# First layer of a graph network: positions found group by group during the first scatter, logits carried in the record, maximum and sum as scans

### What does this kernel compute?

```python
xh = (x @ W).reshape(num_nodes, HEADS, OUT_CH)            # 8 heads of 32
eh = (hyperedge_attr @ W).reshape(num_edges, HEADS, OUT_CH)
alpha = jnp.sum(jnp.concatenate([xh[node], eh[edge]], axis=-1) * att, axis=-1)
alpha = jax.nn.leaky_relu(alpha, 0.2)
amax = jax.ops.segment_max(alpha, node, num_segments=num_nodes)
alpha = jnp.exp(alpha - amax[node])
alpha = alpha / (jax.ops.segment_sum(alpha, node, num_segments=num_nodes)[node] + EPS)
out_e = jax.ops.segment_sum(Binv[edge][:, None, None] * alpha[:, :, None] * xh[node], edge, num_segments=num_edges)
out_n = jax.ops.segment_sum(Dinv[node][:, None, None] * alpha[:, :, None] * out_e[edge], node, num_segments=num_nodes)
```

### What does the change do?

Both classes of ranking by tiles (`Ranks`) go, and so do `Scatter`, `segment_max`, `segment_softmax` and `scale_rows`. In their place:

- The logits of nodes and of hyperedges come from two projections by `W` times `att`, 8 columns wide, ahead of everything else.
- `EdgeStream` takes the edges in 104 turns of 8 groups of 128. A first round counts. A second finds each edge's position by source node (a full sort, not by tile), its position in the hyperedge order, and the hyperedge's 8 logits by one-hot products; it writes a record of 12 numbers, which GpSimd scatters to `by_src` turn by turn. Another 49 issues write each node's logits to the slot of its first edge.
- `EdgeSoftmax` loads the table with 896 consecutive slots to a partition, so that maximum and sum over a node's edges are scans along the free dimension, forward and backward, with a fix across partitions by transposes. The probabilities are divided out there.
- `by_step` transposes the fields to the layout that the later passes use (128 edges of a step across partitions).
- The scatter to `by_dst` (896 issues) begins in `EdgeSoftmax` and goes on beside `by_step`, the projection of the nodes, and the GAT ranking, which is moved behind it.

The diff, cut to its core (names of the blocks' engines: `pool` GpSimd, `dve` VectorE, `pe` TensorE, `act` ScalarE):

```diff
-class Ranks:
...
-def rank_edges(k, *args):
...
-class Scatter:
...
+class EdgeStream:
...
+        pool.iota(self.step_i[:, :], [[1, STEPS]], base=0, channel_multiplier=0).then_inc(self.made, 1)
+        for t in range(TURNS):
+            b = t % 2
+            pool.wait_ge(self.ready, t + 1)
+            for g in range(GROUPS if t < TURNS - 1 else LAST):
+                pool.indirect_dma_start(
...
+    def make_hot(self, dve, t, b):
+        def same(out, src, width):
+            return dve.tensor_tensor(
+                out[b][:, :, :], self.iota16[:, 0:width].unsqueeze(1).to_broadcast([P, GROUPS, width]),
+                src[:, bass.ds(t * GROUPS, GROUPS)].unsqueeze(2).to_broadcast([P, GROUPS, width]), ALU.is_equal)
+        same(self.hot_local, self.keys.local16, P)
+        same(self.hot_tile, self.keys.tile16, NJ)
+        return same(self.hot_chunk, self.keys.chunk16, MJ)
+    def make_rows(self, dve, i, b):
+        t = i * 2 + b
+        dve.tensor_tensor(self.hot_want[b][:, :, :], self.iota16[:, 0:MJ].unsqueeze(1).to_broadcast([P, GROUPS, MJ]),
+                          self.keys.want16[:, bass.ds(t * GROUPS, GROUPS)].unsqueeze(2).to_broadcast([P, GROUPS, MJ]),
+                          ALU.is_equal)
+        dve.wait_ge(self.rows_ok[b], i * 32 + 32)
+        for to, of in ((self.local_hot[b], self.row_src[b]), (self.hyper_hot[b], self.row_dst[b])):
+            ins = dve.tensor_scalar(to[:, :, :], of[:, :, :], self.part_f[:, :], None, ALU.is_equal)
+        return ins
...
+        def count(i, last):
+            for b in (0, 1):
+                if not is_first(i):
+                    dve.wait_ge(self.counted, i * 2 + (b - 1))
+                self.make_hot(dve, i * 2 + b, b).then_inc(self.hot, 1)
...
+        def rest(t, b):
+            dve.wait_ge(self.coarse, t + 1)
+            dve.tensor_tensor(self.run_lo[b][:, :, :], self.run, self.run_hi[b][:, :, :],
+                              ALU.subtract).then_inc(self.fine, 1)
+        def record(i, b):
+            t = i * 2 + b
+            rec, slot = self.rec[b], self.slot[b]
+            at = bass.ds(t * GROUPS, GROUPS)
+            dve.wait_ge(self.lined, t + 1)
+            link(dve.tensor_tensor(self.line[:, :, :], self.line_before, self.line_run[:, :, :], ALU.add))
+            dve.tensor_tensor(self.line_run[:, :, :], self.line_run[:, :, :], self.line_all, ALU.add)
+            link(dve.tensor_tensor(self.line[:, :, :], self.line[:, :, :], self.hot_chunk[b][:, :, :], ALU.mult))
+            dve.sem_inc(self.line_taken, 1)
+            if not is_first(i):
+                dve.wait_ge(self.stored[b], i * (GROUPS * 16))
+            dve.tensor_copy(rec[:, :, 0:3], self.keys.packed[:, at, :])
+            dve.tensor_reduce(rec[:, :, 3], self.line[:, :, :], AX.X, ALU.add)
+            dve.wait_ge(self.placed, t + 1)
+            link(dve.tensor_tensor(self.picked[:, :, :], self.found, self.hot_tile[b][:, :, :], ALU.mult))
+            dve.sem_inc(self.taken, 1)
+            link(dve.tensor_reduce(self.place[:, :], self.picked[:, :, :], AX.X, ALU.add))
+            dve.wait_ge(self.sided, t + 1)
+            link(dve.tensor_tensor(
+                self.side[:, :, :, :],
+                self.ps_side[:, :, 0:MJ * H0].rearrange("p g (c h) -> p g h c", h=H0),
+                self.hot_want[b][:, :, :].unsqueeze(2).to_broadcast([P, GROUPS, H0, MJ]), ALU.mult))
+            dve.sem_inc(self.side_taken, 1)
+            dve.tensor_reduce(rec[:, :, 4:REC], self.side[:, :, :, :], AX.X, ALU.add)
+            link(dve.scalar_tensor_tensor(self.place[:, :], self.keys.outside[:, at], NOWHERE, self.place[:, :],
+                                          ALU.mult, ALU.add))
+            link(dve.tensor_copy(slot[:, :], self.place[:, :]))
+            dve.sem_inc(self.ready, 1)
+        rest(0, 0)
+        def body(i, last):
+            for b in (0, 1):
+                if not (last and b == 1):
+                    rest(i * 2 + (b + 1), 1 - b)
+                record(i, b)
+                if not last:
+                    self.make_hot(dve, i * 2 + (b + 2), b)
+                    self.make_rows(dve, i + 1, b).then_inc(self.hot, 1)
+        turns(dve, TURNS // 2, body, link, 14, tail=True)
...
+        def update(b, alone=True):
+            if alone:
+                pe.matmul(self.run, k.ident16[:, :], self.run_hi[b][:, :, :], start=True, stop=False)
+                pe.matmul(self.run, k.ident16[:, :], self.run_lo[b][:, :, :], start=False, stop=False)
+            for g in range(GROUPS):
+                ins = pe.matmul(self.run[:, g, :], self.hot_local[b][:, g, :], self.hot_tile[b][:, g, :],
+                                start=False, stop=alone and g == GROUPS - 1)
+            return ins
+        def equals(b):
+            for c in (0, 1):
+                some = slice(c * 4, c * 4 + 4)
+                pe.matmul(self.ps_equal[:, some, :], k.ident16[:, :], self.later16[:, :, :], start=True, stop=False)
+                for g in range(c * 4, c * 4 + 4):
+                    ins = pe.matmul(self.ps_equal[:, g, :], self.local_hot[b][:, g, :], self.local_hot[b][:, g, :],
+                                    start=False, stop=g % 4 == 3)
+            ins.then_inc(self.equal, 1)
...
+        def body(i, last):
+            for b in (0, 1):
+                t = i * 2 + b
+                reached(pe, self.line_taken, i * 2 + b)
+                pe.matmul(self.line_before, self.before16[:, :], self.hot_chunk[b][:, :, :], start=True, stop=True)
+                pe.matmul(self.line_all, self.ones16[:, :], self.hot_chunk[b][:, :, :], start=True,
+                          stop=True).then_inc(self.lined, 1)
+                pe.wait_ge(self.fine, i * 2 + (b + 1))
+                update(b).then_inc(self.updated, 1)
+                reached(pe, self.taken, i * 2 + b)
+                pe.wait_ge(self.earlier, i * 2 + (b + 1))
+                for g in range(GROUPS):
+                    own = self.local_hot[b][:, g, :]
+                    for n in range(3):
+                        pe.matmul(self.found[:, g, :], own, self.first_parts[:, g, n, :], start=n == 0, stop=False)
+                    for part in (self.run_hi[b], self.run_lo[b]):
+                        pe.matmul(self.found[:, g, :], own, part[:, g, :], start=False, stop=False)
+                    ins = pe.matmul(self.found[:, g, :], self.before_me[b][:, g, :], self.hot_tile[b][:, g, :],
+                                    start=False, stop=True)
+                ins.then_inc(self.placed, 1)
+                reached(pe, self.side_taken, i * 2 + b)
+                for g in range(GROUPS):
+                    for n in range(3):
+                        ins = pe.matmul(self.ps_side[:, g, 0:MJ * H0], self.hyper_hot[b][:, g, :],
+                                        self.hyper_parts[:, :, n, :], start=n == 0, stop=n == 2)
+                ins.then_inc(self.sided, 1)
+                if not (last and b == 1):
+                    pe.wait_ge(self.hot, i * 2 + (TURNS + 2 + b))
+                    equals(1 - b)
...
+        def coarse(b):
+            act.copy(self.run_hi[b][:, :, :], self.run).then_inc(self.coarse, 1)
+        def mask(t, b):
+            act.wait_ge(self.equal, t + 1)
+            act.activation(self.before_me[b][:, :, :], self.ps_equal[:, :, :], ACT.Relu).then_inc(self.earlier, 1)
...
+class EdgeSoftmax:
...
+        link(dve.scalar_tensor_tensor(work[:, :], self.keep[0][:, :], float(STEPS), column[:, :], ALU.mult, ALU.add))
+        link(dve.tensor_reduce(self.limit[:, 0:1], work[:, :], AX.X, ALU.min))
...
+        def scan_both(into, gates, start, join, last):
+            for h in range(H0):
+                dve.tensor_tensor_scan(into[:, :, h], gates[0][:, :], value[:, :, h], start, join, last)
+                link(dve.tensor_tensor_scan(mirrored(self.back[h % 2][:, :]), mirrored(gates[1][:, :]),
+                                            mirrored(value[:, :, h]), start, join, last))
+                dve.tensor_copy(self.tail[:, 0, h:h + 1], into[:, STEPS - 1, h:h + 1])
+                link(dve.tensor_copy(self.tail[:, 1, h:h + 1], self.back[h % 2][:, 0:1]))
...
+        scan_both(most, self.reset, NEVER, ALU.add, ALU.max)
+        self.cross(dve, link, 1, True, True)
+        for h in range(H0):
+            for n in (0, 1):
+                ins = link(dve.scalar_tensor_tensor(most[:, :, h], self.hide[n][:, :], self.carry[:, n, h:h + 1],
+                                                    most[:, :, h], ALU.add, ALU.max))
+        for n in range(PIECES):
+            at = slice(n * P, (n + 1) * P)
+            dve.tensor_tensor(value[:, at, :], value[:, at, :], most[:, at, :], ALU.subtract).then_inc(self.shifted, 1)
+        self.slots(dve, link)
+        dve.wait_ge(self.exped, PIECES)
+        scan_both(most, self.keep, 0.0, ALU.mult, ALU.add)
+        self.cross(dve, link, 2, True, False)
+        for h in range(H0):
+            for n in (0, 1):
```

(244 more changed lines are left out.)

853 lines of the change are left out of this document (437 added, 416 removed).

### Where does the old version spend its time?

One profiled execution on the slowest core, in us unless ns is written; L12 is line 12 of the kernel. 1 busy time (PEld: TensorE's weight loads), 2 busy tenths in 40 slices (PEclk: granted clock), 3 DMA queues, 4 the chain that ended last, 5 costly groups with the idle time before them and its releaser, 6 DMA issues. The chain is left out here.

```text
span 11732.5 us, 138476 instructions
## 1 busy us (share of the span) xinstructions
PE 6154.9 (52%) x35503; PEld 4566.2 (39%) x35798; DVE 5977.4 (51%) x13582; ACT 1471.9 (13%) x3185; POOL 7829.5 (67%) x7933
## 2 busy tenths in 40 slices
PE   0146652777788201555544554899825555387600
PEld 0045541555588200333333333555414443354400
DVE  7864442999866202666656665233216666222114
ACT  0023320222222000000000000233210000122100
POOL 0388856766577774777777773777747776377773
PEclk9987776999855555777767776999967777698855
DMA  1000011000000002222222222100013333122213
GB/s 58 8 3 2 2 30 26 8 8 8 6 1 1 1 1 83 89 90 90 88 86 90 90 90 42 31 1 1 1 30 100 100 99 89 38 47 45 44 19 116
DMA packets 396491, 516.99 MB, mean 44 GB/s; under 512 B 174748, under 2 KB 306881, under 8 KB 394930
## 3 DMA queue, kind: packets, MB, share of 16 engines
q0 software_dynamic: 277440, 367.82, 13.6%
q1 hardware_dynamic: 86998, 115.49, 2.9%
q10 hardware_dynamic: 31900, 32.09, 0.8%
HBM read 430.60 MB, written 87.17 MB: 44 GB/s over the span
## 5 line engine op out<-in xcount | busy, mean ns | idle before, releaser
L1157 PE MATMUL ps_sum<-msg,hot 128*128 128x256 f32 (+1 forms) x3456 | 1285.4, 551 | 1998.7 <-DVE msg L1118 729.8
L1157 PEld LDWEIGHTS ps_sum<-msg,hot 128*128 128x128 f32 x3456 | 980.2, 291 | 2303.5 <-issue 784.5
L716 POOL DMA_INDIRECT by_src<-fields,slot_src x850 | 1104.2, 1299 | 440.1 <-issue 341.7
L716 POOL DMA_INDIRECT by_gat<-g_fields,slot_gat x1024 | 1005.0, 981 | 491.3 <-issue 323.7
L2271 POOL DMA_INDIRECT rows<-gat_table,from_i x1024 | 1004.5, 981 | 351.2 <-issue 311.7
L741 POOL DMA_INDIRECT rows<-node_h,from_src x848 | 965.6, 1139 | 394.0 <-issue 272.6
L741 POOL DMA_INDIRECT rows<-hyper_out,to_hyper x880 | 993.3, 1129 | 320.5 <-issue 281.7
L741 POOL DMA_INDIRECT rows<-node_h,to_dst x880 | 873.7, 993 | 395.0 <-issue 281.3
L832 DVE TENSOR_REDUCE most<-ps_max 128x8 f32<-128x1024 f32 x880 | 1064.1, 1215 | 114.6 <-PE ps_max L878 114.2
L1131 DVE TENSOR_TENSOR acc<-acc,ps_sum 128x128 f32 x3520 | 876.1, 286 | 458.2 <-PE ps_sum L1157 434.8
L693 POOL DMA_INDIRECT by_dst<-record,where x880 | 863.8, 982 | 343.8 <-issue 242.2
(11 more groups left out here) (437 smaller groups left out, 11762.5 us busy)
## 6 DMA issues: line engine op xcount, KB each, us to landing
expert_y<-y_rows ACTq DMA_DIRECT2D x28, 896.0 KB, 4.1
y<-expert_y SPq DMA_DIRECT2D x28, 896.0 KB, 12.9
node_h<-rows SPq DMA_DIRECT2D x21, 896.0 KB, 4.1
by_gat<-g_fields,slot_gat POOLq DMA_INDIRECT x1024, 2.1
rows<-gat_table,from_i POOLq DMA_INDIRECT x1024
rows<-hyper_a,to_hyper POOLq DMA_INDIRECT x880, 2.3
by_dst<-record,where POOLq DMA_INDIRECT x880
rows<-hyper_out,to_hyper POOLq DMA_INDIRECT x880, 2.7
```

What stands on the lines that cost most here:

```text
L716: pool.indirect_dma_start(out=self.out, out_offset=bass.IndirectOffsetOnAxis(ap=self.slot[:, at:at + 1], axis=0), in_=self.fields[:, at, : ...
L1157: pe.matmul(ps[u][:, 0:width], hot[h][:, u, :], msg[h][:, u, 0:width], start=True, stop=True).then_inc(summed, 1)
```

### How long did it take before?

| | |
|---|---|
| median of three runs | 11762.52 us (11756.98 to 11763.9) |
| profiled execution | 11734.64 us, its span 11732.5 us |
| busy: POOL (GpSimd) | 7829.5 us, 67% of the span |
| busy: PE (TensorE) | 6154.9 us, 52% |
| busy: DVE (VectorE) | 5977.4 us, 51% |
| busy: ACT (ScalarE) | 1471.9 us, 13% |
| granted TensorE clock, mean | 0.753 |

### Faster or slower?

Change in run time: -9.8%.

The changed kernel takes 10600.81 us (median of four runs, 10597.21 to 10603.98) against 11759.75 us before: 1159 us less, a ratio of 0.9016 with a 95% interval of 0.900 to 0.9032.

What follows compares the result with a forecast made beforehand. No single engine bounded the replaced stretch; in the new one GpSimd's issues would bound the positions. Its blocks summed to about 3690 against 4533 us, some 840 less, perhaps 10 less behind: 10910 us, range 10720 to 11150.

Steps and rivals of the forecast that it cites:

- The order of the blocks and their limits: Stretch up to the hyperedge table's load: serial blocks, GpSimd bounding positions, VectorE the softmax, GAT ranking hiding 624 scatters.
- 183 issues in 300 us, 1.64 each, so 1440 us: Position stage: 830 issues and 49 for the nodes, priced from GpSimd's issues beside the old GAT ranking.
- The new turn hides behind GpSimd: Position stage: a turn's work, with twice VectorE's of the GAT turn, takes some 10 us against GpSimd's 13 to 14.
- hand-overs that add up to 23: Position turns not overlapping: TensorE, ScalarE, VectorE hand-overs reach 23 us a turn, adding about 1000, time 11900; slower 0.05.
- Projections, norm and keys: Start of the new stretch, after blank tables: two narrow projections, norm and key loading take 210 us.
- Node projection with 192 issues of the second scatter: Block ahead of the moved GAT ranking: projecting the nodes with 192 scatters beside it takes 290 us.
- Counting and its sums: First round over the edges: 104 turns at about 1.6 us, with the sums behind it 200 us.
- Softmax with its first scatters and the transposing: After positions: VectorE's scans 84 us, with the rest about 280; 65 until first scatters end; transposing fields 52.
- GAT ranking: Last large block before the hyperedge table's load: again 1100 us, hiding 624 scatters (1020 us).
- The sums behind it: Part of the kernel after the replaced stretch: changes little, perhaps 10 us less.

### Why was the prediction right in its direction and wrong in its size?

The forecast was 10910 us with a range of 10720 to 11150; the kernel takes 10601. The order of the blocks and their limits were as forecast (they are serial, the stage that finds the positions is bound by GpSimd's issues, and the GAT ranking hides most of the second scatter), and the largest term was mis-sized.

**The main cause of the outcome.** The attention's passes over the table were replaced by shorter blocks, and the second scatter (the indirect DMA issues that write the hyperedge table), which had stood on the path by itself, now runs beside a block with another limit. It takes both: with the whole scatter put into a block of its own, and nothing else changed, the new kernel took 11478.0 us in one run, so 877 of the 1159 us are gone; with the scatter uncovered, the shorter blocks leave a gain of 282.

In the kernel before, the 880 issues began with the pass of the sum, whose arithmetic ended 610 us before the next block could begin; without that scatter the kernel before took 11156.8 us in one run, 594 less. In the kernel after, the probabilities are ready ahead of the GAT ranking, and 624 of 896 issues run beside that ranking, which takes 1105 us with them and 1102 without. (The ranking had covered 650 of the 850 issues of the first scatter before; these now go out while the positions are found.)

The 877 us are not the worth of the move, since in the kernel before the scatter had run for 699 us beside the arithmetic of the pass of the sum. Counted from the kernel before, an estimate from the traces is this. In the new kernel the scatter still holds up the path by some 210 us (the node projection takes 255 us with 192 issues and 74 without, the transposing 46 and 20, the GAT ranking 3 more) in place of 594, which is some 380 us. The other 760 of the 1143 us by which the hyperedge table is loaded earlier are the blocks themselves: rankings by tile, the passes of maximum and sum and the scaling (411, 1255, 1309 with the scatter, and 87 us) went, and counting, positions with the first scatter, scans and transposing (228, 1212, 391) came, beside smaller moves. The new kernel without its second scatter was not run, so this split is worked out and not measured.

**The term that failed: "183 issues in 300 us, 1.64 each, so 1440 us" for the positions.** The stage took 1212 us. That it would be bound by GpSimd's issues was right, but the price was read from issues of 125 rows, and the new ones have 128. The description of the kernel before gives 128 rows to one issue of the first scatter; in fact its 106,250 edges lay as 125 x 850 and went out in 850 issues. The median issue took 1195 ns with 125 rows and 972 with 128. With 125 rows put into the new stage it took 1190, the stage 1389 us and the kernel 10772.8; with 128 rows in the old one it took 972 (and that kernel 11705.9 us, 45 less, in one run). So 177 of the 228 us are the row count. The other 51 are what is left between 1389 and 1440: the 49 issues that write the nodes' logits have 128 rows in any case, and issues were lengthened less by what ran beside them (mean 1.285 us, against 244.37 / 183 = 1.335 in the stretch that the price came from); this is worked out, and no run took it apart.

**The new turn hides behind GpSimd: right, with more room than forecast.** The forecast was some 10 us of work in a turn of 13 to 14, and its strongest way to a slower kernel was hand-overs that add up to 23. The turn takes 11.65 us, of which VectorE waits 3.9 for the scatter of two turns earlier to land and is busy for 7.0. So the work and the hand-overs of all engines fit into 11.65 us; how short the turn would be without that wait was not measured, since TensorE works during it too.

**Smaller terms.** Projections, norm and keys: 210 forecast, 160 measured. Node projection with 192 issues of the second scatter: 290 and 255. That is about 1.5 us an issue, where the issues took 0.97 and a pause of 0.31, 1.28 together. Counting and its sums: 200 and 228. Softmax with its first scatters and the transposing: 397 and 391. GAT ranking: 1100 and 1105. Together these make up the other 70 us or so by which the changed part came out shorter than forecast. The sums behind it were to shrink by 10 us and the rest grew by 13.

### What carries over to other kernels?

Where a scatter that GpSimd issues is as long as a pass, look for a block with another limit that needs none of its results, and reorder the program so that the scatter's input is ready ahead of that block: here 624 issues beside such a block cost it 3 us, and the kernel with its scatter in a block of its own takes 877 us more. Before a price per issue is taken over from one stage to another, compare the minimum and median of its issues with those of other issues in the same profile (1195 against 972 ns here), and ask what is different about their shape; a mean hides it behind the lengthening by neighbours. Padding a tile from 125 to 128 partitions with indices that point outside the table gave 45 us in the old kernel (one run), with some 7 us of clearing already paid.

### What did the runs show of the hardware?

- **An indirect DMA issue costs GpSimd more with 125 rows than with 128**: 1185 to 1195 ns against 970 to 972 (minimum to median), with records of 20 bytes and, at 1186 to 1190 against 971 to 972, of 48 bytes. Records of 8, 20, 32, 44 and 48 bytes with 128 rows all have medians of 971 to 972.
- **Issues are lengthened by what runs beside them.** The second scatter in a block of its own had a mean of 977 ns, beside the other blocks 1096, with a median of 971 or 972 in both. Beside the node projection, in which VectorE was busy for 17 of 255 us, an issue took 0.97 us in the mean (186.82 us for 192); in the first 213 us of the GAT ranking, in which VectorE was busy for 210, it took 1.30 (171.22 for 132). The Trainium skill says on the page "DMA: Bandwidth & Descriptors", in the section "SWDGE vs HWDGE vs iDMA", that GpSimd builds descriptors in state that some of VectorE's modes lock it out of; the means here agree, though no run took VectorE's instructions away one by one, and the modes were not read from the traces.
- **One head at a time is dear on VectorE.** In the softmax an elementwise operation over 896 elements that lie 8 apart took 1766 to 1824 ns (2.0 ns an element), over 896 in a row 1091 to 1093 (1.2 ns), and the same kinds of operation over all 7168 in a row 7626 (1.06 ns). A scan took 2.0 us either way: 1999 to 2027 ns for 896 elements 8 apart, 1.99 us for 850 contiguous ones in the kernel before. A reciprocal of 1024 elements took 6553 ns, the dearest group of that stage (45.9 us).
